# A graph network's third stage: the mix product split into fp32r parts, with a new order of the units, and projections with a bank for each product

**Trace summary.** The page is one execution under the profiler, slowest core; times in us unless marked ns, Lnnn a source line. Parts: engine busy times, 40 slices in busy tenths (PEclk is TensorE's granted clock), DMA queues, the critical chain, the costliest instruction groups (busy, mean ns, idle before and its releaser), DMA issues.

```text
span 2043.5 us, 37443 instructions
## 1 busy us (share of the span) xinstructions
PE 1990.2 (97%) x14080; PEld 1513.2 (74%) x14080; DVE 1749.6 (86%) x3583; ACT 1334.1 (65%) x1643; POOL 698.6 (34%) x384
## 2 busy tenths in 40 slices
PE   8999989988999999999999999999999999999997
PEld 3444577867888888888767777777777777777775
DVE  5998889976888888887688999999999999999996
ACT  0000168755454544443379999999999999999996
POOL 1331242330000000000463455555555464545421
PEclk9999999998999999999999999999999999999999
DMA  9888889957777777776542222232322332322300
GB/s 365 317 298 298 303 314 344 357 220 278 260 266 271 276 263 260 261 269 198 168 145 72 90 79 71 97 99 64 101 69 78 99 90 73 93 76 79 98 13 6
DMA packets 104737, 366.69 MB, mean 179 GB/s; under 512 B 9201, under 2 KB 31217, under 8 KB 100465
## 3 DMA queue, kind: packets, MB, share of 16 engines
q1 hardware_dynamic: 103792, 362.20, 51.2%
q0 software_dynamic: 768, 2.10, 0.3%
HBM read 353.78 MB, written 10.49 MB: 178 GB/s over the span
## 4 chain that ended last, share of the span: by engine, by line
PE 87%; DVE 7%; POOL 3%; ACT 2%; issue 1%; DMA 0%; SPq 0%; ACTq 0%; DVEq 0%; POOLq 0%
PE turned L803 23%; PE pair L786 12%; PE sums L820 12%; PE pair L611 10%; PE turned L674 5%; PE turned L683 5%; PE sums L683 5%; DVE low L1256 3%; PE pair L576 3%; PE pair L578 3%; PE pair L577 3%; PE sums L829 1%; POOL rstd L1091 1%; POOL var_e L1089 1%; PE pair L768 1%
## 5 line engine op out<-in xcount | busy, mean ns | idle before, releaser
L803 PE MATMUL turned<-ident,score 128*128 128x128 f32 x4096 | 525.8, 275 | 0.7 <-ACT probt L1033 0.4
L1024 ACT ACTIVATE score<-score,negmax 128x2048 f32<-128x2048 f32 x256 | 512.7, 2005 | 16.0 <-DVE negmax L1496 7.2
L803 PEld LDWEIGHTS turned<-ident,score 128*128 128x128 f32 x4096 | 464.7, 142 | 73.5 <-issue 36.5
L1033 ACT COPY probt<-turned 128x512 f32<-128x512 f32 x704 | 372.2, 593 | 75.5 <-PE turned L803 71.0
L1483 DVE CUSTOM_DVE_ANT_0 score<-pair,mask 128x1024 f32<-128x1024 f32 x256 | 306.7, 1218 | 30.1 <-PE pair L786 29.1
L1483 DVE CUSTOM_DVE_ANT_0 score<-pair,xb 128x1024 f32<-128x1024 f32 x256 | 306.9, 1218 | 29.1 <-PE pair L786 29.1
L786 PE MATMUL pair<-keys,qs 128*128 128x512 f32 x1024 | 326.2, 426 | 4.1 <-DVE qmax L1483 3.1
L1089 POOL TENSOR_SCALAR var_e<-mv 128x2 f32<-128x2 f32 (+1 forms) x48 | 40.2, 837 | 810.8 <-DVE mv L1425 461.5
L1146 POOL TENSOR_SCALAR mask<-rows 128x1024 bf16<-128x1024 f32 x64 | 232.5, 3633 | 92.9 <-DMA rows<-in_adj_rows 89.3
L1146 POOL TENSOR_SCALAR xb<-rows 128x1024 bf16<-128x1024 f32 x64 | 232.5, 3632 | 72.7 <-DMA rows<-in_adj_rows 69.2
L1380 DVE SCALAR_TENSOR_TENSOR mix<-cols,dis,turned 128x256 f32<-128x256 f32 x512 | 222.1, 476 | 37.8 <-PE turned L674 36.0
(11 more groups left out here) (138 smaller groups left out, 2734.8 us busy)
## 6 DMA issues: line engine op xcount, KB each, us to landing
raw<-in_adj_cols SPq DMA_DIRECT2D x128, 1024.0 KB, 5.0
rows<-in_adj_rows SPq DMA_DIRECT2D x32, 2048.0 KB, 7.6
cols<-in_adj_cols SPq DMA_DIRECT2D x128, 512.0 KB, 4.7
rows<-in_adj_rows SPq DMA_DIRECT2D x128, 512.0 KB, 4.3
qs<-q_dram SPq DMA_DIRECT2D x128, 64.0 KB
q_dram<-q_out SPq DMA_DIRECT2D x8, 512.0 KB, 3.6
rest_in<-rest_dram SPq DMA_DIRECT2D x16, 256.0 KB, 6.1
xa<-in_x SPq DMA_DIRECT2D x4, 512.0 KB, 10.8
```

The lines of the kernel that those rows point to most:

```text
L803: mm = pe.transpose(turned[slot][:, m * P:(m + 1) * P], score[s % 2][:, t * P:(t + 1) * P], ident[:, :])
L1024: act.activation(score[s % 2][:, m], score[s % 2][:, m], ACT.Exp, bias=negmax3[:, s % 2:s % 2 + 1], accum_out=den3[:, h, half_, i:i + 1]). ...
L1033: act.copy(probt[:, 4 * q:4 * q + 4, i * P:(i + 1) * P], turned[bank_no[STEPS * jj + s, q] % 3][:, :].rearrange("p (m n) -> p m n", m=4))\
```

**Timings so far.**

| | before |
|---|---|
| median of 3 runs | 2044.4 us (2043.44 to 2045.3) |
| profiled execution | 2045.29 us, span 2043.5 us |
| granted TensorE clock, mean | 0.991 |
| PE busy | 1990.2 us (97%) |
| PEld busy | 1513.2 us (74%) |
| DVE busy | 1749.6 us (86%) |
| ACT busy | 1334.1 us (65%) |
| POOL busy | 698.6 us (34%) |
| mix products (L683), first to last | 482.2 to 978.8 us |

**Task.**

```python
def _L2_gnn_ref(t, x, adj, alpha, beta):
    deg = jnp.clip(adj.sum(axis=1), 1.0)
    dis = deg ** (-0.5)
    adj_norm = dis[:, None] * adj * dis[None, :]
    diffusion = adj_norm @ x - x
    norms = jnp.maximum(jnp.linalg.norm(x, axis=-1), COS_EPS)
    sim = x @ x.T / (norms[:, None] * norms[None, :])
    attn = jax.nn.softmax(beta * sim * adj, axis=1)
    return diffusion + jax.nn.sigmoid(alpha) * (attn @ x - x)
...
x = _layernorm(x + _L2_gnn_ref(...))
# fourth layer: q, k, v = x @ W + b in four heads of 32, masked softmax, gated skip
x = _layernorm(x + _L3_gnn_ref(...))
```

**Modification.** The mix product is made of three fp32r products (x high with mix high, x low with mix high, x high with mix low). The parts of x are made in the second stage and at the start of the third, by ScalarE and VectorE; the parts of the mix by ScalarE (high) and GpSimd (low), in six buffers instead of four. Turnings stand twelve units behind the scores, products five half units behind the turnings and in pairs. Exponentials and scalings go by halves of 2048, between the high parts. The adjacency rows come in quarters. The third stage's result goes to memory and is read back for the projections, and each product of the projections has a PSUM bank of its own. The core of the diff:

```diff
+MIX = 6
...
+        spread_to = [turned[1][:, :], pair[0][:, CW:QW], pair[1][:, 0:CW], pair[1][:, CW:QW]]
...
-        xa = sb("xa", [P, N])
-        xb = sb("xb", [P, N])
+        plain = ExitStack()
+        xa = sb("xa", [P, N], F32, plain)
+        xb = sb("xb", [P, N], F32, plain)
+        plain.close()
+        x2_lo = sb("x2_lo", [P, N], F32R)
+        x2_hi = sb("x2_hi", [P, N], F32R)
...
-        rows2 = [sb(f"rows2_{i}", [P, N], F32, l2) for i in range(HT)]
+        rows2 = [sb(f"rows2_{k}", [P, QW], F32, l2) for k in range(NQ)]
...
-        mix = [sb(f"mix{k}", [P, 2, HW], F32, l2) for k in range(4)]
+        mix_at = ExitStack()
+        mix = [sb(f"mix{k}", [P, 2, HW], F32, mix_at) for k in range(MIX)]
+        mix_at.close()
+        mix_lo = [sb(f"mix_lo{k}", [P, 2, HW], F32R, l2) for k in range(MIX)]
+        mix_hi = [sb(f"mix_hi{k}", [P, 2, HW], F32R, l2) for k in range(MIX)]
...
-        LAG2 = UNITS + 3
+        LAG2 = UNITS + 4
         EARLY2 = NQ - 1
+        LAGP = 5
+        NRM = 4
+        RS = 2 * UNITS
+        N_TAU = UNITS * (HC + 2)
...
+            def load_rows2(tau):
+                jj, u = divmod(tau, UNITS)
+                i, k = divmod(u, NQ)
+                sp.dma_start(rows2[k][:, :], a_rows[HT * jj + i, :, QW * k:QW * k + QW]).then_inc(rows2_in[k], 16)
...
+                sp.dma_start(rest_dram[1, jj, :, :], x3_out[jj % 2][:, :]).then_inc(x3_saved[jj % 2], 16)
+            def load_x3c(j):
+                for b in range(2):
+                    sp.wait_ge(x3_saved[b], 16 * (j + 1))
+                wait(sp, x3_turn, j - 1)
+                src = rest_dram[1, 2 * j:2 * j + 2, :, :].rearrange("c p n -> p c n")
+                sp.dma_start(x3c[j % 2][:, :].rearrange("p (c n) -> p c n", c=2), src).then_inc(x3c_in[j % 2], 16)
...
+            def turn2_of(r):
+                c, v = divmod(r, RS)
                 wait(pe, mix_done, r - 1)
+                pe.wait_ge(scaled2, 2 * HT * c + (HT + 1 if v < RS // 2 else 2 * HT))
                 for m in range(2):
-                    t = 4 * v + 2 * s + m
+                    t = 2 * v + m
                     for i in range(HT):
-                        mm = pe.transpose(turned[slot][:, m * HW + i * P:m * HW + (i + 1) * P],
-                                          prob[b][i][:, t * P:(t + 1) * P], ident[:, :])
+                        mm = pe.transpose(turned[r % 2][:, m * HW + i * P:m * HW + (i + 1) * P],
+                                          prob[c % 2][i][:, t * P:(t + 1) * P], ident[:, :])
                 mm.then_inc(turn2, 1)
 
-            def mix_product(r, v, s, b):
-
-                pe.wait_ge(mix_done, r + 1)
+            def mix_product(r):
+                c, v = divmod(r, RS)
+                o = mix_sums[c % 2][:, 0:HW]
+                if v == 0:
+                    wait(pe, fin2, FIN2 * (c - 1))
+                if c == 0 and v % 4 == 0:
+                    pe.wait_ge(x2_lo_done, v // 2 + 2 if v < 14 else NC)
+                pe.wait_ge(mix_hi_done, r + 1)
                 for m in range(2):
-                    t = 4 * v + 2 * s + m
-                    mm = pe.matmul(mix_sums[b][:, 0:HW], xa[:, t * D:(t + 1) * D], mix[(2 * v + s) % 4][:, m, :],
-                                   start=(t == 0), stop=(t == NT - 1))
+                    t = 2 * v + m
+                    d = slice(t * D, (t + 1) * D)
+                    pe.matmul(o, x2_hi[:, d], mix_hi[r % MIX][:, m, :], start=(t == 0), stop=False)
+                    pe.matmul(o, x2_lo[:, d], mix_hi[r % MIX][:, m, :], start=False, stop=False)
+                pe.wait_ge(mix_lo_done, r + 1)
+                for m in range(2):
+                    t = 2 * v + m
+                    d = slice(t * D, (t + 1) * D)
+                    mm = pe.matmul(o, x2_hi[:, d], mix_lo[r % MIX][:, m, :], start=False, stop=(t == NT - 1))
                 mm.then_inc(mix_mm, 1)
 
-            def body2(jj, b):
-                for u in range(UNITS):
-                    i, k = divmod(u, NQ)
-                    tau = UNITS * jj + u
-                    v = (u - LAG2) % UNITS
-                    c = jj + (u - LAG2) // UNITS
-                    r = 2 * (tau - LAG2)
-
-                    def scores(half_):
-                        if inside(jj, HC) and not (isinstance(jj, int) and tau < EARLY2):
-                            scores2(jj, b, u, half_)
-
-                    parity = (b + (u - LAG2) // UNITS) % 2
-                    scores(0)
-                    if inside(c, HC):
-                        if v == 0:
-                            pe.wait_ge(scaled2, HT * (c + 1))
-                        turn(r, 0, v, 0, parity)
-                    before = inside(c - (v == 0), HC)
-                    if before:
-                        if v == 1:
-                            wait(pe, fin2, FIN2 * (c - 1))
-                        mix_product(r - 2, (v - 1) % UNITS, 0, (parity + (v == 0)) % 2)
-                    scores(1)
-                    if inside(c, HC):
-                        turn(r + 1, 1, v, 1, parity)
-                    if before:
-                        mix_product(r - 1, (v - 1) % UNITS, 1, (parity + (v == 0)) % 2)
-                    if (jj, u) == (HC + 1, 2):
-                        pe.wait_ge(fin2, FIN2 * (HC - 1))
-                        turn_x3(0)
-                    if (jj, u) == (HC + 1, 4):
-                        project_k(0)
-                    if u == 5 and inside(jj - 2, HC):
-                        pe.wait_ge(agg2_out, jj - 1)
-                        for i2 in range(HT):
-                            mm = pe.transpose(mix_sums[b][:, i2 * P:(i2 + 1) * P], agg2[:, i2 * P:(i2 + 1) * P], ident[:, :])
-                        mm.then_inc(nat2, 1)
+            def unit2(tau):
+                jj, u = divmod(tau, UNITS)
+                r = 2 * (tau - LAG2)
+                def scores(half_):
+                    if EARLY2 <= tau < UNITS * HC:
+                        scores2(jj, jj % 2, u, half_)
+                def turns(r):
+                    if 0 <= r < RS * HC:
+                        turn2_of(r)
+                def products(r):
+                    if 0 <= r < RS * HC:
+                        mix_product(r)
+                scores(0)
+                turns(r)
+                scores(1)
+                products(r - LAGP)
+                products(r + 1 - LAGP)
+                turns(r + 1)
+                if u == 7 and jj >= 2:
+                    pe.wait_ge(agg2_out, jj - 1)
+                    o = mix_sums[jj % 2]
+                    for i2 in range(HT):
+                        mm = pe.transpose(o[:, i2 * P:(i2 + 1) * P], agg2[:, i2 * P:(i2 + 1) * P], ident[:, :])
+                    mm.then_inc(nat2, 1)
...
+            def project_kv(j):
                 pe.wait_ge(x3t_done, j + 1)
                 if j > 0:
-                    pe.wait_ge(pp_dve, PPD * (j - 1) + 1)
-                pe.matmul(turned[1][:, :], wk[:, :], x3t[j % 2][:, :], start=True, stop=True).then_inc(pp_mm, 1)
+                    pe.wait_ge(pp_act, PPA * (j - 1) + 3)
+                columns(j, turned[1], wk)
+                if j > 0:
+                    pe.wait_ge(pp_dve, PPD * (j - 1) + 2)
+                rows(j, sums, wv)
...
             def project(j):
-                c = j % 2
-
-                def rows(o, w, taken):
-                    wait(pe, pp_dve, PPD * (j - 1) + taken)
-                    for i in range(CT):
-                        mm = pe.matmul(o[:, i * P:(i + 1) * P], x3t[c][:, i * P:(i + 1) * P], w[:, :],
-                                       start=True, stop=True)
-                    mm.then_inc(pp_mm, 1)
-
-                rows(turned[0], wv, 4)
-                if j == 0:
-                    pe.wait_ge(fin2, FIN2 * HC)
-                rows(turned[2], ws, 3)
+                if j > 0:
+                    pe.wait_ge(pp_dve, PPD * (j - 1) + 3)
+                columns(j, turned[0], wq)
                 if j + 1 < NC:
                     turn_x3(j + 1)
-                pe.wait_ge(pp_dve, PPD * j + 2)
-                pe.matmul(turned[0][:, :], wq[:, :], x3t[c][:, :], start=True, stop=True).then_inc(pp_mm, 1)
                 if j == 0:
                     pe.wait_ge(spread_done, 1)
                 pe.wait_ge(pp_dve, PPD * j + 1)
                 for h in range(HEADS):
-                    if h < 2:
-                        wait(pe, pp_act, PPA * (j - 1) + 3 + h)
-                    else:
-                        wait(pe, pp_dve, PPD * (j - 1) + 3 + h)
+                    if j > 0 and h == 1:
+                        pe.wait_ge(pp_act, PPA * (j - 1) + 4)
+                    if j > 0 and h > 1:
+                        pe.wait_ge(pp_dve, PPD * (j - 1) + 2 + h)
                     for w in range(2):
-                        mm = pe.matmul(banks[h], spread[:, h, w, :], k_out[c][:, w, :], start=(w == 0), stop=(w == 1))
```

(271 more changed lines are left out.)

138 lines of the change are left out of this document (22 added, 116 removed).

**Forecast.** The prediction took TensorE to bound the third stage before, and engine order to bind after the change. Its terms, 30 - 4 - 3 + 5, gave 28 us saved: 2016 us, range 1992 to 2034.

**Effect.** New time over old: 1.0169, so slower.

The changed kernel takes 2080.0 us (median of 4 runs, 2072.5 to 2082.8) against 2044.8 us: ratio 1.0169, 95% interval 1.0148 to 1.0189. It is 35 us slower, and outside the range that was given.

A forecast was written before the change was run, and what follows sets the result against it.

The forecast's parts named there:

- six fp32r records of 256 columns in 0.67 us instead of four fp32 in 0.87: Third stage, TensorE's mix product: the cheaper records cut its unit from 3.98 to about 3.57 us.
- A chunk by TensorE alone: Third stage: eight units fall from 31.8 to 28.5 us, alone worth 53 us over the kernel.
- VectorE: 26.7 us a chunk: Third stage: VectorE's old busy share of a chunk, 26.1 us, plus one more pass, some 26.7 us.
- ScalarE's late exponentials: Third stage, around unit 7: ScalarE's order delays VectorE's normalizing in unit 1, a wait of about 2.8 us a chunk.
- the 29.8 that it went on with: Third stage: expected chunk time with VectorE's wait, near 29.8 us, saving 15 x 2.0 = 30 us.
- The last twelve units: Third stage's end, without scores: GpSimd's 2.74 us exceeds TensorE's 2.2, giving about 4 us back.
- Splitting x ahead of the stage: Second stage: splitting x costs VectorE some 3 us.
- Projections: After the third stage: a bank for each product may save 5 us of their idle time.
- The way to a slower kernel that was named: Exponentials stall VectorE over 5 us a chunk and x3's memory round trip stalls projections: about 2062 us; slower given 0.09.

**Why the prediction was wrong.**

The forecast was 2016 us, a gain of 28; measured were 2080 us against 2045, a loss of 35.

**The main cause.** GpSimd's new subtraction of the low part (sixteen a chunk, 1.30 us each, both inputs in SBUF) holds up the instructions of VectorE that read two SBUF tensors, and the scaling of 128 fp32 columns from SBUF to SBUF that ends the layer norm, when they meet it: they wait until it ends. A product of one column went from 159 to 1148 ns. Two of the three small instructions of VectorE's softmax normalizing are held so, and TensorE's next turnings wait for what stands behind them; it idled 2.5 us in each chunk. With the three small instructions rewritten so that each reads one SBUF tensor, and GpSimd's work untouched, the kernel took 2028.3 us, 51.7 less than the changed kernel and 0.9924 (0.9908 to 0.9941) of the kernel before. With the subtraction cut to one column, which leaves the low part of the mix out of the result, and VectorE's code untouched it took 2018.1 us. The Trainium skill, SBUF — State Buffer, section "Who interferes with whom", states this rule: VectorE's second pair of ports is GpSimd's only one, an instruction with two SBUF inputs contends with a GpSimd instruction that reads SBUF, and one with at most one SBUF input outside the two-port modes does not. By that rule the products should have been held and the reciprocal not, and the trace agrees: 1.27 and 1.02 us against 0.16.

**TensorE: six fp32r records of 256 columns in 0.67 us instead of four fp32 in 0.87.** This term was right. From the first record of a pair of products at 702.42 us to what follows the pair it is 1.41 us, 0.705 for each six, against the 0.67 forecast, and weight loads of 0.19 us stayed hidden at a spacing of 0.117. A chunk by TensorE alone was forecast as 28.5 us and measured as 29.8, where GpSimd's work was cut and TensorE was busy in 40.00 of 40 us. Of the 1.3 us, 0.6 are the products (16 x 0.035) and 0.3 that a chunk before took 32.1 and not 31.8; the rest was not traced.

**VectorE: 26.7 us a chunk.** This is the step that failed. It took the old stage's busy share and added one pass, so it priced the instructions with GpSimd idle (1.66 of 40 us busy) while the same text gave GpSimd 22 us of new work a chunk. It put the cost of the two engines' meeting at nothing without a reason. VectorE measured 30.7 us a chunk; the four held kinds (two products of one column, a sum of 256 columns and the scaling of 128) make 4.2 us of that, which leaves about 26.6. With GpSimd's subtraction cut to one column VectorE was busy 26.9 us a chunk, against the 26.7 forecast.

**ScalarE's late exponentials: VectorE waits 2.8 us a chunk.** The wait is real but was mis-sized: VectorE waits for ScalarE's exponentials 0.8 us, in one of the two row blocks of a chunk. The forecast's own terms, 26.7 and 2.8, make 29.5 us a chunk and not the 29.8 that it went on with. That 29.8 us is also what TensorE alone was measured to need is coincidence.

**What the hold set off.** The held chain, the softmax normalizing, stands in VectorE's order ahead of the mix that TensorE waits for. TensorE then stood still (busy 0.47 us of 708 to 710), and in eight of the thirteen chunks from 519.55 to 961.25 us the granted clock was at the 1.2 GHz level for 3.4 us after that; in the other five TensorE idled as long and the clock stayed at 1.00. A chunk took 34.6 us with the fall and 33.0 without, so the fall cost 1.6 us each time, 12.6 in all. The forecast did not see that turnings twelve units behind the scores, with products in between, make VectorE's readout of unit 3 wait for the turning of the same unit: 1.0 us in a chunk of 33.0, 2.1 to 2.6 in one of 34.6. With that turning put ahead of the products alone, the kernel took 2055.6 us, 24 less than the changed kernel; with the chain already freed, the same edit gave nothing (2029.7 against 2028.3 us). So it adds to a stall that something else must begin. With the turning ahead, every chunk took 32.1 us at full clock: of the 24 us about half are the clock's falls that no longer came, and the other half 0.9 us in each of thirteen chunks.

**The other terms.** The last twelve units, which have no scores, were forecast 4 us longer (the prices named there, 12 x (2.74 - 2.2), make 6.5) and came out 11.8 longer (46.0 against 34.2 us); with GpSimd's work cut they took 39.1, so 6.9 of it are GpSimd's pace and holds, and 4.9 stay, where the products follow five half units later; that this lag is their cause is argued, not shown. Splitting x ahead of the stage: 3 us forecast, and the stage began 3.2 later. Projections: 5 us saved forecast, none found, 64.3 us before and 65.1 after. Their chain after holds long waits for the third stage's result to be read back:

```profile
1032.29 4.22 DMA q_dram<-q_out
...
1037.37 8.04 DMA x3c<-rest_dram
...
1052.04 7.68 DMA x3c<-rest_dram
```

A read-back of 8 us is issued behind the reading of q, which waits for q's store; that a bank per product saved idle time which this took back is likely, but was not tried.

**The other side.** The way to a slower kernel that was named, exponentials over 5 us late and the read-back stalling the projections (2062 us), was not the one that happened: the loss came through GpSimd and VectorE, and was larger.

**What to carry to other kernels.**

Before giving GpSimd work with SBUF inputs, list VectorE's instructions that will run beside it by their operands: each that reads two SBUF tensors can last until GpSimd's instruction ends, however small it is, so the short ones in a chain between engines are the dear ones. Rewriting them to one SBUF tensor (a reduction, a per-partition scalar) cost 55 ns for each product here and nothing for the sum, and was worth 51.7 us. When a stall of an engine is found, look for its source before its echoes: moving the turning gave 24 us with the stall in place and nothing without it.

**What the hardware showed that was not expected.**

- A short instruction is held as a long one is: a product of 128x1 that began 0.02 us into GpSimd's 128x512 subtraction ended with it (1.27 us instead of 0.16), and the next product ended with the next subtraction.
- Which operands are held: two SBUF tensors (159 to 1148 ns for one column, 485 to 1144 for 256 columns) and a tensor_scalar of 128 fp32 columns from SBUF to SBUF (342 to 538), all only when they meet a subtraction: the second sum of 256 columns in a chunk, also with two SBUF tensors, found GpSimd idle and kept its 485 ns in 15 of 16 chunks; in the one where it met a subtraction it took 1367. Not held: one input in PSUM and one in SBUF (the mix, 472 against 476 ns), a reciprocal (164), a reduction (157), and a tensor_scalar of one column (212 to 217 ns in all 64 uses, over 40 of which began beside a subtraction).
- Another instruction of GpSimd held VectorE for its first part only. Its mask work in the fourth stage has one SBUF input and takes 3.63 us. VectorE's sum of two SBUF tensors there takes 0.16 us alone. All 28 of these sums that began in the first 0.9 us of a mask instruction ended 1.05 us after its start (182 to 648 ns long); the 14 that began later in one took 155 to 158 ns. One of the 28, from the timelines of the changed kernel:

```profile
1178.02 0.65 DVE L1626 SCALAR_TENSOR_TENSOR dsum<-den 128x2 f32<-128x2 f32 x1
...
1177.62 3.65 POOL L1238 TENSOR_SCALAR mask<-rows 128x1024 bf16<-128x1024 f32 x1
```
